# A two-layer vision tower with two expert mixtures: paced weight transfers, earlier gathers, and the last block's rows added on chip

### What is the reference?

```python
h = tok(x, W)                                            # patches @ W
h = h + attn0(layernorm(h))                              # 16 heads
h = h + ffn0(layernorm(h))
h = h + attn1(layernorm(h))
h = h + ffn1(layernorm(h))

# ffn0: 8 experts, hidden 1024, two chosen experts per row, plus a shared expert
h1 = einsum('th,efh->etf', x, Wu) + bu[:, None, :]
y = einsum('etf,ehf->eth', gelu(h1), Wd) + bd[:, None, :]
out = einsum('te,eth->th', w, y) + (gelu(x @ sWu.T + sbu) @ sWd.T + sbd) * 0.1

# ffn1: 9 experts, hidden 704, two chosen experts per row
for e in range(9):
    out = out + cw[:, e:e+1] * ((silu(x @ w1[e].T) * (x @ w3[e].T)) @ w2[e].T)
```

### What was edited?

- The weights of the five double blocks lie two slots further on (the second mixture's slots 0 and 1 are free of them), and `hT` moves by 64 elements.
- SyncE issues the weights of double block 0 when the routing is known, of 1 after the transposes of double block 0, of 2 after the stores of the sums and the bias load, and of 3 and 4 after the first down product of double blocks 0 and 1. The second mixture's experts 0 and 1 are fetched after the first down product of double blocks 2 and 3; before, expert 0 came right behind the sums and expert 1 after the last products.
- GpSimd issues the gather of double block 2 before it waits for the stores of the sums, and from there on gathers three double blocks ahead instead of two.
- Both halves of the last double block are added by one-hot products; GpSimd adds no rows of it to DRAM and releases the read of the sums when the additions of the other double blocks have landed.
- In the second mixture's last block ScalarE copies the second part of the turned activations, which VectorE copied, and TensorE runs nine 128x128 bf16 products that nothing reads ahead of the down product.

```diff
@@ -157,7 +157,7 @@
 
         shT = dims(R1[:, 0:8 * TOK], 8, TOK)
         sbd = R1[:, 4608:4864]
-        hT = [dims(slot(7, 2048 * i, 2048), 8, PAIR) for i in range(2)]
+        hT = [dims(slot(7, 64 + 2048 * i, 2048), 8, PAIR) for i in range(2)]
         xb0 = [slot(8, D * i, D) for i in range(4)]
         xbT0 = [dims(slot(8, 1024 + 512 * i, 512), 2, PAIR) for i in range(2)]
         bdw = [slot(8, 2048 + D * i, D) for i in range(2)]
@@ -172,7 +172,8 @@
         picks = [R2[:, 640:640 + 4 * 45], wA[:, 0:4 * 45]]
         xbT = [dims(R2[:, 512 + 256 * i:512 + 256 * (i + 1)], 2, P) for i in range(2)]
 
-        hot = [dims(t, NT, P) for t in (slot(8, 2560, NT * P), R1[:, 3584:3584 + NT * P])]
+        hot_double = [dims(slot(8, 2560 + NT * P * i, NT * P), NT, P) for i in range(2)]
+        hot = dims(R1[:, 3584:3584 + NT * P], NT, P)
         hot0 = dims(R1[:, 2048:2048 + NT * P], NT, P)
         token = [rt[:, 180:180 + BLOCKS[0]], rt[:, 430:430 + BLOCKS[1]]]
 
@@ -229,7 +230,7 @@
         s_hot, s_last, s_out = sem("s_hot"), sem("s_last"), sem("s_out")
 
         def double(d, off, n):
-            at = SLOT + d % SURE * SLOT0 + off
+            at = 2 * SLOT + d % SURE * SLOT0 + off
             return W[:, at:at + n]
 
         def load_double(eng, d, loaded):
@@ -349,14 +350,21 @@
                     sp.dma_start(a["xn"][L][t * P:t * P + ROWS[t], :], xln[0:ROWS[t], t, :]).then_inc(s_xn[L], 16)
                 if L == 0:
                     sp.wait_ge(s_slots[0], 1)
-                    for d in range(SURE):
-                        load_double(sp, d, in_double[d])
+                    load_double(sp, 0, in_double[0])
+                    sp.wait_ge(s_xtr[0], 1)
+                    load_double(sp, 1, in_double[1])
                 sp.wait_ge(*((s_ve[4], NT) if L else (s_shev, NT)))
                 for t in range(NT):
                     sp.dma_start(a["sums"][L][t * P:t * P + ROWS[t], :], h[0:ROWS[t], t, :]).then_inc(s_acc[L], 16)
                 if L == 0:
                     sp.dma_start(abias[:, :], a["attn_bias1"]).then_inc(in_attn[1], 16)
-                    load_expert(0)
+                    for d in range(2, SURE):
+                        if d > 2:
+                            sp.wait_ge(s_down[0], 2 * d - 5)
+                        load_double(sp, d, in_double[d])
+                    for s in range(2):
+                        sp.wait_ge(s_down[0], 2 * (SURE + s) - 5)
+                        load_expert(s)
 
             rows(0)
             sp.wait_ge(s_added, 1)
@@ -364,7 +372,6 @@
                 sp.dma_start(h[0:ROWS[t], t, :], a["sums"][0][t * P:t * P + ROWS[t], :]).then_inc(s_back[t], 16)
 
             sp.wait_ge(s_last, 1)
-            load_expert(1)
             load_expert(2)
             load_expert(3)
 
@@ -464,13 +471,16 @@
                 g.wait_ge(s_index[0], 1)
                 gather(0)
                 gather(1)
+                gather(2)
                 g.wait_ge(s_index[0], 2)
                 g.wait_ge(s_acc[0], 16 * NT)
                 used = blocks_used(0, g, SURE, DOUBLES)
                 for d in range(SURE - 1):
-                    gather(d + 2)
-                    if d == SURE - 2:
+                    if d < SURE - 2:
+                        gather(d + 3)
+                    else:
                         with g.If_cmp(used, SURE, 'IS_GT'):
+                            gather(SURE + 1)
                             weights(SURE)
                     add(2 * d)
                     add(2 * d + 1)
@@ -481,8 +491,9 @@
                         return
                     with g.If_cmp(used, d + 1, 'IS_GT'):
                         if d + 2 < DOUBLES:
-                            gather(d + 2)
                             with g.If_cmp(used, d + 2, 'IS_GT'):
+                                if d + 3 < DOUBLES:
+                                    gather(d + 3)
                                 weights(d + 2)
                         add(2 * d)
                         add(2 * d + 1)
@@ -491,8 +502,7 @@
                         last(d)
 
                 def last(d):
-                    add(2 * d)
-                    g.wait_ge(s_add[0], 16 * (2 * d + 1))
+                    g.wait_ge(s_add[0], 32 * d)
                     g.sem_inc(s_added, 1)
 
                 rest(SURE - 1)
@@ -867,10 +877,13 @@
                     if last:
                         pe.wait_ge(s_xtev[0], min(d + 2, DOUBLES))
                         pe.wait_ge(s_hot, HOTS[0][1])
-                        pe.wait_ge(s_yev[0], 2 * d + 2)
-                        for t in range(NT):
-                            n = ROWS[t]
-                            mm(PS[0:n, t, 0:D], hot[0][:, t, 0:n], ys[1], start=True, stop=True).then_inc(s_last, 1)
+                        for j in range(2):
+                            pe.wait_ge(s_yev[0], 2 * d + j + 1)
+                            for t in range(NT):
+                                n = ROWS[t]
+                                last = mm(PS[0:n, t, 0:D], hot_double[j][:, t, 0:n], ys[j], start=(j == 0), stop=(j == 1))
+                                if j == 1:
+                                    last.then_inc(s_last, 1)
 
                 def first():
                     turn_rows(1)
@@ -974,9 +987,12 @@
                         up(b + 1, 1 - par, 1, 1, e1)
                     if k < BLOCKS[1] - 2:
                         rows_turn(b + 2, par, 2)
+                    if not more:
+                        pe.wait_ge(s_xtev[1], min(b + 2, BLOCKS[1]))
+                        for _ in range(9):
+                            mm(PS[:, 7, 0:P], ones_b[:, :], ones_b[:, :], start=True, stop=True)
                     down(b, par, k, expert_of(b))
                     if not more:
-                        pe.wait_ge(s_xtev[1], min(b + 2, BLOCKS[1]))
                         add_last(b, par)
 
                 def add_last(b, par):
@@ -984,7 +1000,7 @@
                     pe.wait_ge(s_yev[1], b + 1)
                     for t in range(NT):
                         n = ROWS[t]
-                        mm(PS[0:n, t, 0:D], hot[1][:, t, 0:n], ys[par], start=True, stop=True).then_inc(s_last, 1)
+                        mm(PS[0:n, t, 0:D], hot[:, t, 0:n], ys[par], start=True, stop=True).then_inc(s_last, 1)
 
                 def first():
                     pick_first_rows()
@@ -1173,6 +1189,10 @@
                         gate(b + 1, 1 - par, k + 1, 1)
                     if k < BLOCKS[1] - 2:
                         rows_copy(b + 2, par, 2)
+                    if k == BLOCKS[1] - 1:
+                        ac.wait_ge(s_atr[1], 2 * b + 2)
+                        ac.wait_ge(s_down[1], b)
+                        nc.scalar.copy(actT[:, 512:FCH[1] * P], PS[:, 5, 0:FCH[1] * P - 512]).then_inc(s_atev[1], 1)
 
                 def first():
                     rows_copy(0, 0, 0)
@@ -1523,9 +1543,9 @@
                            ).then_inc(s_bdw, 1)
                     if last:
                         v.wait_ge(s_hot, HOTS[0][0])
-                        for t in range(NT):
-                            made = TS(hot[0][:, t, :], const("iota"), float(P * (t + 1)),
-                                      token[0][:, 2 * d + 1:2 * d + 2], ALU.add, ALU.is_equal)
+                        for j, t in ((j, t) for j in range(2) for t in range(NT)):
+                            made = TS(hot_double[j][:, t, :], const("iota"), float(P * (t + 1)),
+                                      token[0][:, 2 * d + j:2 * d + j + 1], ALU.add, ALU.is_equal)
                         made.then_inc(s_hot, 1)
                     v.wait_ge(s_bdw, 2 * d + 2)
                     for j in range(2):
@@ -1563,13 +1583,14 @@
                         hidden(b + 1, 1 - par, k + 1, 0)
                     if k > 0:
                         turned(b, par, k, 0)
-                        turned(b, par, k, 1)
+                        if k < BLOCKS[1] - 1:
+                            turned(b, par, k, 1)
                     if early:
                         hidden(b + 1, 1 - par, k + 1, 1)
                     if k == BLOCKS[1] - 1:
                         v.wait_ge(s_hot, HOTS[1][0])
                         for t in range(NT):
-                            last = TS(hot[1][:, t, :], const("iota"), float(P * (t + 1)), token[1][:, b:b + 1], ALU.add,
+                            last = TS(hot[:, t, :], const("iota"), float(P * (t + 1)), token[1][:, b:b + 1], ALU.add,
                                       ALU.is_equal)
                         last.then_inc(s_hot, 1)
                     v.wait_ge(s_down[1], b + 1)
```

### What did one profiled run look like?

One profiled execution on the slowest core, in us unless ns is written; L12 is line 12 of the kernel. 1 busy time (PEld: TensorE's weight loads), 2 busy tenths in 40 slices (PEclk: granted clock), 3 DMA queues, 4 the chain that ended last, 5 costly groups with the idle time before them and its releaser, 6 DMA issues.

```text
span 407.3 us, 5792 instructions
## 1 busy us (share of the span) xinstructions
PE 364.8 (90%) x2170; PEld 262.7 (64%) x2170; DVE 160.8 (39%) x466; ACT 99.7 (24%) x227; POOL 115.2 (28%) x104
## 2 busy tenths in 40 slices
PE   8988999999996899888769779999799999999963
PEld 4655777777675778767637446666467777765542
DVE  0369885464210011010364549666832232223222
ACT  1042342351053041232013165432111111111100
POOL 0074301532101133331332926020321333223330
PEclk9999999999999799998998989999989999999988
DMA  7900000508998031230379649468043898885324
GB/s 250 357 27 2 2 0 2 163 0 316 406 402 349 10 52 13 40 49 7 40 242 432 190 139 427 183 251 304 16 162 108 283 335 327 281 282 210 39 31 130
DMA packets 19667, 69.84 MB, mean 171 GB/s; under 512 B 3312, under 2 KB 14128, under 8 KB 16688
## 3 DMA queue, kind: packets, MB, share of 16 engines
q1 hardware_dynamic: 15312, 63.34, 41.5%
q0 software_dynamic: 4320, 6.03, 8.2%
HBM read 62.68 MB, written 6.68 MB: 170 GB/s over the span
## 4 chain that ended last, share of the span: by engine, by line
PE 38%; DMA 14%; issue 11%; DVE 7%; POOL 3%; ACT 2%; SPq 1%; POOLq 0%; DVEq 0%; ACTq 0%
PE psum L925 13%; PE psum L950 8%; DMA sums<-phase_buffers,add_index 5%; PE psum L856 4%; DMA expert_slots<-normalized,gather_index 4%; DMA values<-phase_buffers 2%; PE psum L725 2%; PE psum L937 2%; PE psum L594 2%; POOL expert_slots L445 1%; PE psum L669 1%; PE psum L747 1%; DMA phase_buffers<-values 1%; PE psum L707 1%; PE psum L635 1%
## 5 line engine op out<-in xcount | busy, mean ns | idle before, releaser
L925 PE MATMUL psum<-expert_slots,row_buffers 128*128 128x352 f32 (+1 forms) x240 | 61.3, 463 | 1.2 <-ACT row_buffers L1158 1.2
L925 PEld LDWEIGHTS psum<-expert_slots,row_buffers 128*128 128x128 f32 (+1 forms) x240 | 32.9, 169 | 20.4 <-issue 7.4
L856 PE MATMUL psum<-expert_slots 128*128 128x256 f32 x160 | 38.7, 403 | 1.6 <-issue 1.6
L950 PE MATMUL psum<-expert_slots,phase_buffers 128*128 128x256 f32 (+1 forms) x180 | 36.5, 412 | 1.8 <-DVE phase_buffers L1557 1.8
L516 POOL DMA_INDIRECT out<-phase_buffers,add_index x13 | 20.6, 1583 | 61.3 <-DMA out<-phase_buffers,add_index 45.1
L424 POOL TENSOR_TENSOR expert_slots<-phase_buffers,consts 128x576 f32<-128x576 f32 x24 | 29.1, 1233 | 29.5 <-PE psum L669 22.7
L856 PEld LDWEIGHTS psum<-expert_slots 128*128 128x128 f32 x160 | 32.1, 204 | 7.0 <-issue 2.3
L1536 DVE SCALAR_TENSOR_TENSOR phase_buffers<-psum,slot_weights,expert_slots 128x256 f32<-128x256 f32 x10 | 4.8, 484 | 78.6 <-PE psum L856 76.3
L847 PE MATMUL psum<-expert_slots 128*128 128x256 f32 x160 | 35.2, 379 | 0.0
L847 PEld LDWEIGHTS psum<-expert_slots 128*128 128x128 f32 x160 | 30.3, 190 | 4.1
L950 PEld LDWEIGHTS psum<-expert_slots,phase_buffers 128*128 128x128 f32 (+1 forms) x180 | 26.6, 184 | 8.4 <-DVE phase_buffers L1557 2.3
(11 more groups left out here) (193 smaller groups left out, 523.7 us busy)
## 6 DMA issues: line engine op xcount, KB each, us to landing
expert_slots<-in_experts SPq DMA_DIRECT2D x17, 2176.0 KB, 9.3
expert_slots<-in_experts SPq DMA_DIRECT2D x5, 2180.0 KB, 19.7
expert_slots<-in_experts SPq DMA_DIRECT2D x1, 2048.0 KB, 9.3
expert_slots<-in_patches SPq DMA_DIRECT2D x6, 288.0 KB, 4.4
phase_buffers<-values SPq DMA_DIRECT2D x12, 144.0 KB
normalized<-xln SPq DMA_DIRECT2D x8, 128.0 KB, 5.7
out<-h SPq DMA_DIRECT2D x8, 128.0 KB, 4.1
expert_slots<-in_tok_w SPq DMA_DIRECT2D x6, 128.0 KB, 4.8
```

Source lines behind the costliest of these rows:

```text
L856: last = mm(PS[:, 4 + j, 0:D], hT[d % 2][:, f, j * P:(j + 1) * P], double(d, 2048 + f * D, D), start=(f == 0), stop=(f == 7))
L925: last = mm(PS[rows, bank, 0:seg], xbT[par][:, c, rows], slot(i, part * 2 * HID[1] + c * HID[1] + s * seg, seg), start=(c == 0), stop=(c = ...
L950: last = mm(y[rows, :], actT[:, f * P + rows.start:f * P + rows.stop], slot(i, base + f * D, D), start=(f == 0), stop=(f == FCH[1] - 1))
```

### How fast was the old version?

| what | kernel before |
|---|---|
| median of 3 runs | 406.92 us |
| the profiled execution, its own time | 409.0 us |
| its span in the profile | 407.3 us |
| mean granted TensorE clock | 0.967 |
| TensorE busy | 364.8 us (90%) |
| VectorE busy | 160.8 us (39%) |
| ScalarE busy | 99.7 us (24%) |
| GpSimd busy | 115.2 us (28%) |
| DMA moved | 69.84 MB, mean 171 GB/s |
| chain that ended last | PE 38%, DMA 14%, issue 11%, DVE 7% |

### What was predicted before the run?

The prediction took TensorE to set the first mixture's pace but run dry at the transposes, waiting for gathered rows. Its terms: 12 + 3 + 2 + 4 = 21 us, so 406.9 - 21 = 386 us, range 379 to 393 us.

### Faster or slower?

Run time went down by 5.1%.

The changed kernel takes 387.3 us (median of 4 runs, 385.72 to 390.26); the kernel before, beside it, 408.53 us (median of 4, 406.42 to 410.52). The ratio is 0.9489, 95% interval 0.9401 to 0.9578: 21.2 us less between the medians. The profiled execution of the changed kernel is the fastest of its four: it has a span of 384.0 us, with a mean granted clock of 0.991.

The account below looks back on a forecast made before the run.

Parts of the forecast that it names:

- Waits and slow clock in the double blocks: First mixture: gathers three ahead with paced weights remove nearly all TensorE waits, 12 us, and 3 us of slow clock.
- the feared slow end: Paced weights arrive late, TensorE waits 6 us in each of four double blocks: about 410 us; slower by over 1%: 0.02.
- The last double block on chip: First half added on chip takes a 3.68 us transfer off the path; only 2 us counted, given expert 1's load.
- Values and second attention: Values' store of 8.11 us shrinks behind two earlier expert loads; TensorE's 4.5 us wait mostly goes: 4 us.
- The end: Second mixture's end: chain runs through the last block but one's additions and the read back; nothing gained.

### Why was the prediction right?

The prediction was 386 us, range 379 to 393; the time is 387.3 us. The main cause is GpSimd's order: with the earlier gathers alone the kernel took 392.65 us against 407.78 us, 15.1 us less (the whole change: 21.2 us less, against its own runs of the kernel before), and TensorE's waits for gathered rows fell from 12.1 to 1.6 us. Most of the rest is gained at the second attention, 5.4 us by the earlier fetch of expert 1, which frees the values' store; the same fetch costs 4.0 us shortly before. Point by point:

- **Waits and slow clock in the double blocks, 12 + 3 us forecast.** Right: the first output of double block 3 came 15.5 us earlier. The prediction credited it to gathers and pacing together and gave the full weight queue a share of the blame. The runs separate them: the earlier gathers alone brought 13.8 us there, with the weight queue as full as before, so what the sums waited behind mattered only because the gather of double block 2 waited for the sums. Pacing the weights alone made the kernel 10.9 us slower than before (418.65 us): additions next to a load took 8.5 us or more instead of 3.7 us, gathers stood behind them in GpSimd's queue, and TensorE waited 20.2 us for rows. So the feared slow end, put at 410 us, was real, but by late gathers and not by late weights; the changed kernel waited for weights once, for 0.7 us. With the gathers three ahead pacing does no harm in the double blocks, and little good: double block 3's first output came at 174.81 us in the changed kernel and at 176.51 us with the earlier gathers alone.
- **The last double block on chip, 2 us forecast.** Both parts of this term were seen, but both sizes and the place of the cost were wrong. The prediction took a transfer of 3.68 us off the path and subtracted something for additions slowed by expert 1's fetch. From double block 3's first output to the first row sum the time grew from 16.4 to 18.0 us, 1.6 us lost. The adding on chip saves about 1.3 us: with it undone alone that stretch took 21.5 us, 3.5 us more, but 2.2 us of these were TensorE's stop and slower products, and behind the last products the way was 4.3 instead of 3.0 us. Expert 1's fetch costs 4.0 us there (fetched late again, the stretch took 14.0 us), and it costs them on TensorE: ahead of the last down products TensorE stood for 2.8 instead of 0.5 us, and the products then took 8.83 instead of 7.14 us, at a mean granted clock of 0.69 instead of 1.00 over their first half. One addition did slow from 4.4 to 8.0 us, as the prediction feared, but it was not on the path.
- **Values and second attention, 4 us forecast.** Mechanism right, size too small: from the first row sum to the attention's first transposes 29.6 us became 23.1 us, 6.5 us gained. In the changed kernel the store lands after 2.9 us (median of its large pieces) and is off the chain. With expert 1 fetched late again it took 9.47 us and that stretch 28.5 us, so 5.4 of the 6.5 us hang on the earlier fetch; with the earlier gathers alone the stretch also took 28.5 us.
- **The end, 0 forecast.** Right: from the last block but one's output to the end 17.2 us became 17.0 us. The last block's own output came 6.0 us behind it instead of 8.3 us, because its down product took 2.81 instead of 4.34 us, but the chain goes through the DRAM additions. ScalarE's copy and the filling products are not shown to have done even that: with the earlier gathers alone, without either, the product took 2.81 us too and the output came 6.1 us behind; with both, and the last double block's first half added in DRAM again, it took 4.48 us (TensorE's timeline, in this order):

```profile
377.37 2.81 PE L954 MATMUL psum<-expert_slots,phase_buffers 128*64 128x256 f32 x24 [0.90 <-DVE phase_buffers L1561]
...
375.61 4.48 PE L961 MATMUL psum<-expert_slots,phase_buffers 128*64 128x256 f32 x24
```

The two mis-sized terms, -1.6 for +2 and 6.5 for 4, nearly cancel (4.9 against 6), so part of the closeness of 386 to 387.3 us is luck. Beyond the second attention the profiled execution gains another 2.9 us; of these 1.6 us are the first down product of the second mixture (2.86 instead of 4.46 us), and executions of the changed kernel themselves spread from 385.72 (the profiled one) to 390.26 us with clocks from 0.991 to 0.982, so nothing is built on them.

### What carries over to other kernels?

In an in-order queue, an early request that is on the critical path must not stand behind a late one that isn't: move the gather ahead of the wait, before touching the traffic. Spreading bulk transfers over a compute stage puts them next to the small transfers there, so first make sure that nothing urgent waits behind those; then place each bulk transfer by what it delays at either place. Test such parts alone: here the paced weights cost 10.9 us by themselves, and taking a transfer of 3.7 us off the path saved about 1.3 us, because the next way was nearly as long.

### What did the runs show of the hardware that was not expected?

The factor by which a small indirect addition slows next to a plain load: 4.4 to 5.0 us from issue to the next issue alone, 8.0 to 11.0 us next to a load of 2.2 MB. In the changed kernel's trace the queues moved this in 176 to 181.5 us (first line) and in 181.5 to 184 us (packets, MB, share of 16 engines' time; hardware_dynamic is the weights, software_dynamic the addition issued at 176.79 us):

```profile
q1 hardware_dynamic: 115, 2.00, 89.4%
...
q0 software_dynamic: 144, 0.13, 33.5%
q1 hardware_dynamic: 19, 0.05, 5.9%
```

The addition lands 7.3 us from issue, against a median of 3.7 us for two without a load in the kernel before: its packets moved only when the weights had almost all gone. The Trainium skill, page "DMA: Bandwidth & Descriptors", section "Queues, rings and completion order", says that each DMA engine takes turns between the queues it has work for, a packet at a time. This trace does not show such turns: in the first 5.5 us none of the addition's packets moved. For the addition issued at 132.84 us, next to another load, 49 of 144 packets moved before 140 us, beside the weights, 46 of them in the last 2 us. Whether the other packets stood in their queue by then is not shown.

TensorE's stop ahead of the last double block's down products, where the program branches, has no releaser in the profile ("issue"). In three traces with expert 1's fetch under way it was 2.8 us (the changed kernel), 4.5 us (the first half added in DRAM again) and 5.3 us in two parts (the paced weights alone); in three without, 0.5 us (expert 1 fetched late), 1.6 us in two parts (the kernel before) and 1.8 us (the earlier gathers alone). Longer stops go with the fetch, one trace of each kernel; what TensorE waits for is not shown.
